# Holding back the second half of the first loads until TensorE has finished its first product

## What was changed

Ahead of the first load of slot 8, SyncE waits for `y_done` to reach 1, that is for the first stage-one product of step 0. The 16 transfers of slots 8 to 15 follow it. Nothing else is altered.

```diff
             for s in range(SLOTS):
+                if s == SLOTS // 2:
+
+                    sync.wait_ge(y_done, 1)
                 load(0, s)
```

## What the kernel has to compute

```python
def _gn(v, G=32, eps=1e-5):
    B_, C_, H_, W_ = v.shape
    g = v.reshape(B_, G, C_ // G, H_, W_)
    m = jnp.mean(g, axis=(2, 3, 4), keepdims=True)
    s = jnp.var(g, axis=(2, 3, 4), keepdims=True)
    return ((g - m) / jnp.sqrt(s + eps)).reshape(v.shape)

def _L0_conv_ref(x, offset):
    off_round = jnp.round(offset)
    disp = _displace(x.reshape(B, P, cpp, h, w), off_round.astype(jnp.int32))   # zeros outside the image
    sub = offset - lax.stop_gradient(off_round)
    d = field[None] + sub[:, None, None, :]
    kernel = jnp.exp(-jnp.sum(d * d, axis=-1) / (2.0 * SIGMA ** 2))
    kernel = kernel / jnp.sum(kernel, axis=(1, 2), keepdims=True)
    return lax.conv_general_dilated(disp, kw, padding=[(c, c), (c, c)], feature_group_count=C, ...)

x = x + _L0_conv_ref(_gn(x), L0_conv_offset)
```

## Where the time went without the edit

| | |
|---|---|
| time, median of 3 | 1216.74 us (1216.17 to 1218.03) |
| profiled execution | 1216.96 us, span 1215.1 us |
| PE / PEld busy | 1169.8 / 1127.1 us (96% / 93%) |
| DVE, ACT, POOL busy | 995.5, 697.5, 660.9 us |
| moved by DMA | 403.01 MB, mean 332 GB/s |
| DMA rate in 20 to 38 us | 343 to 353 GB/s |
| DMA rate in 40 to 42, 42 to 44, 44 to 46 us | 18, 8, 0 GB/s |
| TensorE clock granted in 28 to 34, 34 to 36, 36 to 38 us | 1.00, 0.68, 0.50 |
| TensorE clock granted in 40 to 42, 42 to 44, 44 to 46 us | 0.88, 0.50, 0.76 |
| TensorE busy in 200 to 300 us | 99.49 of 100 us |
| DMA rate in 1000 to 1100 us | 345 GB/s |

### Profiler output for the unedited kernel

How to read it: one execution, slowest core, us unless ns; L and a number is a source line. 1 busy time by engine, 2 the same in 40 slices (tenths; PEclk the granted TensorE clock), 3 DMA queues, 4 the chain that set the end, 5 groups by cost and what they waited for, 6 DMA issues and landing times.

```text
span 1215.1 us, 110760 instructions
## 1 busy us (share of the span) xinstructions
PE 1169.8 (96%) x49408; PEld 1127.1 (93%) x49408; DVE 995.5 (82%) x1530; ACT 697.5 (57%) x595; POOL 660.9 (54%) x1478
## 2 busy tenths in 40 slices
PE   2899999999999999999999999999999999999996
PEld 2899999999999999999999999999999999999996
DVE  7688788888888888788888878878888888878863
ACT  3455655656656565665665665565565566566553
POOL 5455555556565555655556555555655556564551
PEclk9899999999999999999999999999999999999999
DMA  9799999999999999999999999999999999999955
GB/s 311 248 321 334 347 347 344 343 342 345 344 338 342 346 349 345 341 344 345 346 341 346 344 336 349 340 347 344 341 347 339 347 339 350 343 344 343 336 182 185
DMA packets 409765, 403.01 MB, mean 332 GB/s; under 512 B 16528, under 2 KB 409744, under 8 KB 409744
## 3 DMA queue, kind: packets, MB, share of 16 engines
q1 hardware_dynamic: 204944, 201.41, 51.3%
q10 hardware_dynamic: 204800, 201.36, 49.4%
HBM read 201.38 MB, written 201.33 MB: 331 GB/s over the span
## 4 chain that ended last, share of the span: by engine, by line
PE 94%; DVE 2%; issue 2%; POOL 1%; DVEq 0%; POOLq 0%
PE ps L604 59%; PE ps L615 31%; PE ps L596 4%; DVE ay L425 1%; DVE xin L460 1%; POOL norm L294 0%; POOL t_int L232 0%; POOL t_full L238 0%; POOL grid_i L212 0%; DVE xin L463 0%; POOL var L281 0%; POOL rstd L283 0%; DVEq L423 0%; DVE sub L379 0%; DVE tap L341 0%
## 5 line engine op out<-in xcount | busy, mean ns | idle before, releaser
L604 PE MATMUL ps<-ay,norm 32*128 32x128 f32 x24576 | 728.0, 273 | 0.9 <-DVE both L448 0.3
L604 PEld LDWEIGHTS ps<-ay,norm 32*128 32x128 f32 x24576 | 704.6, 187 | 11.0 <-issue 0.7
L549 ACT ACTIVATE y<-ps 128x1536 f32<-128x1536 f32 x256 | 369.7, 1444 | 420.3 <-PE ps L604 420.1
L441 DVE BATCH_NORM_STATS2 stats<-xin 128x6 f32<-128x512 f32 x768 | 475.7, 689 | 0.1
L615 PE MATMUL ps<-ax,y 64*64 64x64 f32 x24576 | 419.4, 220 | 7.8 <-issue 7.6
L615 PEld LDWEIGHTS ps<-ax,y 64*64 64x64 f32 x24576 | 383.8, 135 | 29.6 <-issue 8.6
L294 POOL TENSOR_SCALAR norm<-xin,rstd,bias 128x768 f32<-128x768 f32 x256 | 264.1, 1032 | 211.1 <-PE ps L604 187.6
L463 DVE TENSOR_TENSOR xin<-ps,xin 128x1024 f32<-128x1024 f32 x256 | 312.7, 1222 | 45.7 <-PE ps L615 45.7
L540 ACT ACTIVATE norm<-xin,bias,rstd 128x768 f32<-128x768 f32 x256 | 262.9, 1028 | 73.8 <-issue 73.5
L460 DVE TENSOR_TENSOR xin<-ps,xin 128x512 f32<-128x512 f32 x256 | 175.6, 686 | 150.1 <-PE ps L615 150.1
L274 POOL TENSOR_TENSOR mean_sq<-both 128x4 f32<-128x4 f32 x128 | 25.5, 199 | 218.6 <-DVE both L448 198.2
(11 more groups left out here) (54 smaller groups left out, 188.2 us busy)
## 6 DMA issues: line engine op xcount, KB each, us to landing
xin<-in_x_dram SPq DMA_DIRECT2D x512, 384.0 KB, 5.6
out_dram<-xin ACTq DMA_DIRECT2D x512, 384.0 KB, 6.2
off<-in_L_conv_offset_dram SPq DMA_DIRECT2D x1, 48.0 KB, 3.4
```

The costliest lines, as they stand in the source:

```text
L441: nc.vector.bn_stats(stats[:, s // PAIR % RING, s % PAIR, n, :], xin[:, s].rearrange("p (g q) f -> p q f g", g=GROUPS)[:, n]).then_inc(bn_ ...
L549: nc.scalar.activation(y[:, v].rearrange("p k r a m -> p a (k r) m"), ps[:, v, :, 0:POS * P].rearrange("p a (n m) -> p a n m", m=32), ACT. ...
L604: last = nc.tensor.matmul(ps[:, v, a, P * k:P * (k + 1)], norm[rows, v, r, P * k:P * (k + 1)], ay[rows, k, r, :], start=(r == 0), stop=(r ...
```

## Timing with the edit

The kernel needs nearly the same time, 0.38% less.

The changed kernel takes 1213.15 us (median of 6 runs, 1212.54 to 1214.14). The kernel before, with three more runs beside it, takes 1217.86 us (1216.17 to 1218.76). The ratio is 0.9962, with a 95% interval of 0.9950 to 0.9973: 4.7 us faster. The profiled execution took 1213.86 us, span 1212.0 us. It is 3.1 us shorter in its span than the one of before, which was one of the shorter executions of its kernel; about 1.6 us of the median's difference therefore lies in differences between runs that the two traces don't show.

A forecast was written before the change was run, and what follows sets the result against it. TensorE was taken to bound the kernel from its first product on. About 2 us from its two stops and 0.3 us from the clock gave 1216.7 - 2.3 = 1214.4 us, with a range of 1211.0 to 1217.5 us.

The forecast's parts named there:

- The largest chance: For the whole kernel's time, a change within 0.2% was given 0.48, faster by over 0.2% 0.45, slower 0.07.
- What TensorE gains in the first 50 us is what moves the end: TensorE, busy for over 99% of the middle, moves the kernel's end by its gains or losses in the first 50 us.
- The first stop of 2.02 us goes: In TensorE's first loop pass, the first code packet finds empty queues, so the 2.02 us wait disappears.
- The second stop ends 0 to 3.5 us before 41.0 us: TensorE's later code packet, asked for at about 32.4 us, may come only 0 to 3.5 us earlier, as loads run again.
- A better clock behind the stops: First stage-one group after TensorE's waits, 6.92 us against 5.59 us later: of these 1.3 us, 0.3 us was counted.
- The loads that are held back still come in time: Slots 8 to 15 land from 31 to about 49 us; slot 8 is there when read at about 40 us.
- The risk: With loads running until 49 us, a third code packet can stop TensorE for some 2.5 us more; kernel at 1219.3 us.

## Afterwards

### Why the prediction was right, and the term it had too small

The prediction gave 1214.4 us, 1211.0 to 1217.5 us; measured were 1213.15 us. The direction and the mechanism hold, one term was mis-sized. Some of the closeness is luck: the forecast was a gain of 2.3 us taken from 1216.7 us, and with more runs the kernel before stands at 1217.86 us, so the measured gain is 4.7 us, twice the forecast one. The largest chance, 0.48, had gone to a change within 0.2%; the change is 0.38%.

The main cause of the gain: TensorE's first loop pass waits for its own code, which passes the DMA engines in packets of 0.02 MB, and the first of these packets stood behind the first loads. In the kernel before, TensorE stopped twice for such code, for 2.02 us at 32.38 us and for 2.50 us at 38.51 us. The change leaves the load queue idle from 22 to 31 us; the first packet passes at 28.5 to 29 us in place of 31.5 to 32, and the 2.02 us stop is gone, and with it 1.73 us in the matmuls behind it, which had run at a lower clock. The rest of the way, the second stop included, takes 0.85 us more than before, so the traces show a net gain of 2.9 us up to the steady state. That this is the cause, three variants show. With the loads held back only until 21.8 us, so that the queues were full again when the packet was due, the time was 1217.63 us, that of the kernel before. With them held until 32.8 us, the second packet passed early too and its stop fell from 2.94 to 0.48 us, though the median of 1212.14 us is not shown to be below that of the changed kernel. With the changed kernel's first loop pass written out ahead of the loop, which gives TensorE three packets more to wait for and nothing else to do, there were three stops more and the kernel took 1221.70 us.

The Trainium skill, "Runtime: NRT & Kernel Launch", section "Instruction fetch mechanics", says that an engine's sequencer fetches its code by a DMA queue of its own in blocks of 16 KiB, 256 instructions, while it executes the block before. The traces agree with the block: 9 packets carried 0.15 MB, and from the first stop of the kernel before to its second TensorE ran 127 matmuls with their 127 weight loads. The same section calls the cost mostly hidden; here it was 4.5 us before the change, and the measurement decides. It also says that a taken branch to code outside a window of two pages forces a fetch. In TensorE's loop this is not seen: its body has 386 matmuls and as many weight loads, and in 100 to 1100 us of the kernel after no packet passed TensorE's instruction queue, q8:

```profile
q1 hardware_dynamic: 174883, 171.94, 52.6%
q10 hardware_dynamic: 175140, 172.20, 51.5%
q14 instruction: 6, 0.05, 0.0%
```

- **What TensorE gains in the first 50 us is what moves the end.** Right. The steady state began 2.92 us earlier (49.61 against 52.53 us), and the span is 3.1 us shorter.
- **The first stop of 2.02 us goes.** Right: the 96 matmuls of the first step's second product ran through.
- **The second stop ends 0 to 3.5 us before 41.0 us, where it ended in the kernel before.** Right: at 38.05 us. The stop itself grew from 2.50 to 2.94 us, because its packet still passed behind the loads, at 35.5 to 36 us. The stops together gave 1.58 us; 2 us were forecast.
- **A better clock behind the stops is worth 0.3 us.** This is the term that was mis-sized. The prediction looked for it in the group of 192 stage-one matmuls behind the second stop, which became slower, 7.17 against 6.92 us. It lay between the stops: before, the clock fell to 0.68 and 0.50 in 34 to 38 us, right behind the first stop, and 148 stage-two matmuls with the two sums took 4.60 us; without that stop the clock stayed at 1.00 and they took 2.87 us. That is 1.73 us, more than the 1.58 us that the stops gave. About 1.5 us of it is the clock, as an estimate: with the loads held back only until 21.8 us, the same matmuls took 3.12 us around a stop of 0.69 us, at a clock of 1.00 throughout. So a stop can cost its own length and then a slower clock behind it: the first stop of the kernel before, of 2.02 us, and the second stop in that kernel and in the changed one, of 2.50 and 2.94 us, were each followed by a granted clock of 0.50, while after the stops of 0.48 and 0.69 us in two of the variants it stayed at 1.00.
- **The loads that are held back still come in time.** Right. No engine waited for a load in 30 to 50 us of the changed kernel. The limit is near: with the loads held 3 us longer, VectorE waited for slots 8 and 9 and TensorE for VectorE, 0.81 us.
- **The risk: a third packet stops TensorE for some 2.5 us, and the time is 1219.3 us.** It didn't come about, though that packet did pass behind full queues, at 42 to 42.5 us. The block it follows ends, by the 254 instructions of a block, 83 matmuls into the next stage-one group, and the loop body ends after 32 of these and jumps back to code that is there. With the pass written out, a stop came just after those 83 matmuls. The price was also added up wrong: 1219.3 us is 1216.7 us and the new stop, without the 2.02 us that the first stop gives back even so; with them it is about 1217.2 us.
- **What remains.** The traces give 2.9 to 3.1 us, the medians 4.7 us. The kernel before ran between 1213.97 and 1220.04 us in 20 later runs, median 1217.90 us, so its profiled execution at 1216.96 us was shorter than most. Of these 20, the 13 with a mean granted clock of 0.994 or 0.995 have a median of 1218.36 us and the 7 with 0.996 to 0.998 one of 1217.16 us; the profiled execution had 0.996, and the six runs of the changed kernel 0.996 to 0.998. So part of the rest goes with the clock; where in the kernel it lies stays open, as none of the longer executions was traced.

### What to carry to other kernels

An idle time of TensorE in the first pass of its loop that the profile puts down to "issue" can be missing code: look whether a packet of the instruction queue passes some 2.5 us before it ends, and how full the load queues are ahead of that packet. If the loads have slack, hold those that aren't needed yet until the packet is through; the place of the gate decides, since a gate 8 us earlier gave nothing here. Writing out a loop pass has the price of its code: 8.55 us here.

### What the runs showed of the hardware

- From the passing of a code packet to TensorE going on took 2.2 to 2.9 us at the ten stops in the first 60 us of the five traces (for example 35.7 us and 38.05 us). With full queues and with all but idle ones (33.05 and 35.45 us, 12 GB/s, with the loads held until 32.8 us) it was the same 2.4 us: what the loads delay is the passing of the packet. At full clock 127 stage-two matmuls take about 2.1 us (an estimate from 96 in 1.56 us), less than these 2.4 us, so a short stop is left there even with idle queues.
- A loop body of 772 matmuls and weight loads needed packets for its first pass only: none came in 100 to 1100 us.
- The code at the end of the kernel stopped TensorE too: the chain of the kernel after, 1150 to 1212 us, has two such stops, of the same length as in the kernel before. Their packets passed in 1190.5 to 1191 us, when the queues moved 119 GB/s, and in 1202 to 1202.5 us, at 346 GB/s.

```profile
1192.06 1.42 issue
...
1203.16 1.64 issue
```

- The first stage-one group took between 7.05 and 8.51 us in five traces, with a granted clock of 1.00 in the records of each; what makes this difference isn't shown. The changed kernel's is 0.37 us longer than that of the kernel before.
